# A graph kernel's second block scatters changes into a bias-filled table, and its base rows are made in the last dense pass

### Which function is being tuned?

```python
N, E, C, H = 50000, 25000, 64, 4           # nodes, edges, channels, heads
def _gatv2(x, src, dst, ea, Wl, Wr, We, att, bias):
    xl = (x @ Wl).reshape(N, H, C)
    ...
    alpha = a / denom[dst]                 # softmax over the edges of a node, self loop included
    out = jax.ops.segment_sum(xl[src] * alpha[:, :, None], dst, num_segments=N)
    return out.mean(axis=1) + bias
...
h = jnp.maximum(_layernorm(x, axis=-1), 0.0)
residual = h
for i in range(2):                         # the two blocks
    t = jax.nn.relu(_graph_norm(h, ...))   # per channel, over all nodes
    h = _gatv2(t, src, dst, ea, Wl[i], Wr[i], We[i], att[i], gat_bias[i])
x = x + h + residual
h = jnp.maximum(_layernorm(x, axis=-1), 0.0)
x = x + mlp_layer(h, ...)                  # edge MLP, segment mean, node MLP
```

### What does the change do?

The second block no longer makes base rows for all nodes: `gat_base` is called for the first block alone, and it and the first block's scattered rows leave the first bias out (it is put into the second norm's coefficients through `shift`, one load and two small operations more). The second block's scatter writes change plus bias into a table DY, which the SP queue fills with the bias during the first block's logits; MEAN is zeroed during the second block's logits, in the same way. In the first block ScalarE copies the rows out for the scatter instead of VectorE. The pass h2 becomes `dense_final`: it loads T[1], T[0], DY and x, makes the base rows of T[1] on TensorE (transpose, relu on ScalarE, product with the mean weights) and adds all. Scaling and relu are one operation of VectorE there; GpSimd adds T[0] and DY and centres. Its steps are unrolled. Some loads of the setup move from the first dense pass to a point behind it, on the ACT queue, and the first block's setup waits for them.

```diff
+            with programs(nc) as (block, held):
+                gather_edges(nc, block, held, m, 0)
+                with ExitStack() as parts:
+                    setup_scratch(nc, block, held, a, m, parts)
+                    setup_edges(nc, block, held, m, parts)
+                    gat_weights(nc, block, held, m, weights, parts)
+                meet(nc, held, "setup", block.tensor, block.scalar, block.vector)
+                norm_coefficients(nc, block, held, m, "gn0", a["gn_weight"][0:1, :], a["gn_bias"][0:1, :], a["gn_mean_scale"][0:1, :])
+                meet(nc, held, "norm0", block.tensor, block.scalar, block.vector)
+                gat_base(nc, block, held, m)
+                meet(nc, held, "base0", block.sync, block.tensor, block.scalar, block.vector)
+                gat_logits(nc, block, held, a, m, 0, m["DY"], weights[1]["biasb"])
+                meet(nc, held, "logits0", block.sync, block.tensor, block.scalar, block.vector)
+                gat_softmax(nc, block, held, m, 0)
+                meet(nc, held, "softmax0", block.sync, block.tensor, block.scalar, block.vector, block.gpsimd)
+                gat_values(nc, block, held, m, 0, m["T"][1])
+            m.update(weights[1])
+            with programs(nc) as (block, held):
+                gather_edges(nc, block, held, m, 1)
+                table_stats(nc, block, held, m, 1)
+                meet(nc, held, "stats1", block.tensor, block.scalar, block.vector)
+                norm_coefficients(nc, block, held, m, "gn1", a["gn_weight"][1:2, :], a["gn_bias"][1:2, :], a["gn_mean_scale"][1:2, :],
+                                  shift=a["gat_bias"][0:1, :])
+                meet(nc, held, "norm1", block.sync, block.tensor, block.scalar, block.vector)
+                gat_logits(nc, block, held, a, m, 1, m["MEAN"], None)
+                meet(nc, held, "logits1", block.sync, block.tensor, block.scalar, block.vector)
+                gat_softmax(nc, block, held, m, 1)
+                meet(nc, held, "softmax1", block.sync, block.tensor, block.scalar, block.vector, block.gpsimd)
+                gat_values(nc, block, held, m, 1, m["DY"])
         with programs(nc) as (block, held):
-            dense_norm(nc, block, held, m, "h2", [a["x"], m["T"][2], m["T"][0]], m["XA"], m["H2"], stats=False)
+            dense_final(nc, block, held, a, m)
...
+def setup_scratch(nc, block, held, a, m, ctx):
...
+    @block.scalar
+    def _(act):
+        for to, of in loads:
+            act.dma_start(to, of).then_inc(m["fetched"], 16)
...
+        dve.wait_ge(m["fetched"], m["fetches"])
...
-                    nc.vector.tensor_tensor(
-                        Y[k][0:p, q * SUB:q * SUB + t, :], banks[4 + u % 4][0:p, 0:t * C].rearrange("p (t c) -> p t c", c=C),
-                        m["biasb"][0:p, :].unsqueeze(1).to_broadcast([p, t, C]), ALU.add).then_inc(out, 1)
+                    nc.vector.tensor_copy(Y[k][0:p, q * SUB:q * SUB + t, :],
+                                          banks[4 + u % 4][0:p, 0:t * C].rearrange("p (t c) -> p t c", c=C)).then_inc(out, 1)
...
+            def clear(i):
+                at = slice(i * COLS, min((i + 1) * COLS, GRID))
+                if at.start < GRID:
+                    sp.dma_start(grid_view(table)[:, at, :], FILL[:, 0:at.stop - at.start, :]).then_inc(cleared, 16)
+                elif at.start < GRID + COLS:
+                    sp.dma_start(table[P * GRID:N, :], FILL[0:TAIL, 0, :]).then_inc(cleared, 16)
+
...
+        if onward:
+            @block.scalar
+            def _(act):
+                for c in range(NCH):
+                    act.wait_ge(mixed, c + 1)
+                    if c >= 2:
+                        act.wait_ge(scattered[c % 2], 16 * CT * (c // 2))
+                    nc.scalar.activation(OE[c % 2][:, :, :], row_bank[c % 2][:, 0:CT * C].rearrange("p (t c) -> p t c", c=C),
+                                         ACT.Copy).then_inc(out, 1)
 
...
+def dense_final(nc, block, held, a, m):
+
+    stage = "df"
+    with ExitStack() as ctx:
+        def bufs(name, n, *shape):
+            return [ctx.enter_context(nc.sbuf_tensor(f"{stage}_{name}{k}", [P, *shape], F32)) for k in range(n)]
+
+        X, T0, T1, DY, CEN, SQ, OUT = [bufs(n, 2, SUP, C) for n in ("sum", "first", "second", "change", "centred", "squares", "out")]
...
+        @block.sync
+        def _(sp):
+            for s in range(STEPS):
+                (p, t), k = shape(s), s % 2
+                if s >= 2:
+                    sp.wait_ge(turned, NB * (s - 1))
+                    sp.wait_ge(joined, s - 1)
+                sp.dma_start(T1[k][0:p, 0:t, :], of(m["T"][1], s)).then_inc(loaded[k], 16)
+                if s >= 2:
+                    sp.wait_ge(added, s - 1)
+                    sp.wait_ge(centred, s - 1)
+                    sp.wait_ge(sum_stored[k], 16 * (s // 2))
+                for to, table in ((T0, m["T"][0]), (DY, m["DY"]), (X, a["x"])):
+                    sp.dma_start(to[k][0:p, 0:t, :], of(table, s)).then_inc(loaded[k], 16)
+            for k in range(2):
+                sp.wait_ge(stored[k], 16 * (STEPS // 2))
+                sp.wait_ge(sum_stored[k], 16 * (STEPS // 2))
+
+        @block.tensor
+        def _(pe):
+            def turn(s, u):
+                k, q = s % 2, u - NB * s
+                pe.wait_ge(loaded[k], 64 * (s // 2 + 1))
+                if u >= 4:
+                    pe.wait_ge(hidden, u - 3)
...
+            def mix(s, u):
+                pe.wait_ge(hidden, u + 1)
+                if u >= 4:
+                    pe.wait_ge(summed, u - 3)
...
+        @block.gpsimd
+        def _(pool):
+            def join(s):
+                (p, t), k = shape(s), s % 2
+                pool.wait_ge(loaded[k], 64 * (s // 2 + 1))
+                nc.gpsimd.tensor_tensor(T0[k][0:p, 0:t, :], T0[k][0:p, 0:t, :], DY[k][0:p, 0:t, :], ALU.add).then_inc(joined, 1)
+
+            def centre(s):
+                (p, t), k = shape(s), s % 2
+                pool.wait_ge(meaned, 2 * s + 2)
+                if s >= 2:
+                    pool.wait_ge(scaled, s - 1)
+                nc.gpsimd.tensor_tensor(CEN[k][0:p, 0:t, :], X[k][0:p, 0:t, :],
+                                        R[k][0:p, 1, 0:t].unsqueeze(2).to_broadcast([p, t, C]), ALU.add).then_inc(centred, 1)
+
+            join(0)
+            for s in range(STEPS):
+                if s + 1 < STEPS:
+                    join(s + 1)
+                centre(s)
+
+        @block.vector
+        def _(dve):
+            def add(s):
+                (p, t), k = shape(s), s % 2
+                dve.wait_ge(joined, s + 1)
+                x = X[k][0:p, 0:t, :]
+                nc.vector.tensor_tensor(x, x, T0[k][0:p, 0:t, :], ALU.add).then_inc(added, 1)
+                dve.wait_ge(added, s + 1)
+                for u in units(s):
+                    at = (u - NB * s) * SUB
+                    n = 1 if s == NSUP else SUB
+                    dve.wait_ge(mixed, u + 1)
+                    x = X[k][0:p, at:at + n, :]
+                    nc.vector.tensor_tensor(x, banks[4 + u % 4][0:p, 0:n * C].rearrange("p (t c) -> p t c", c=C), x,
+                                            ALU.add).then_inc(summed, 1)
+
+            def mean(s):
+                (p, t), k = shape(s), s % 2
+                r = R[k]
+                dve.wait_ge(summed, units(s)[-1] + 1)
+                nc.vector.tensor_reduce(r[0:p, 0, 0:t], X[k][0:p, 0:t, :], AX, ALU.add).then_inc(meaned, 1)
+                dve.wait_ge(meaned, 2 * s + 1)
+                nc.vector.tensor_scalar(r[0:p, 1, 0:t], r[0:p, 0, 0:t], -1.0 / C, None, ALU.mult).then_inc(meaned, 1)
+
...
+            def scale(s):
+                (p, t), k = shape(s), s % 2
+                dve.wait_ge(rooted, s + 1)
+                nc.vector.reciprocal(R[k][0:p, 3, 0:t], R[k][0:p, 3, 0:t]).then_inc(inverted, 1)
+                dve.wait_ge(inverted, s + 1)
+                if s >= 2:
+                    dve.wait_ge(stored[k], 16 * (s // 2))
+                nc.vector.scalar_tensor_tensor(OUT[k][0:p, 0:t, :], CEN[k][0:p, 0:t, :], 0.0,
+                                               R[k][0:p, 3, 0:t].unsqueeze(2).to_broadcast([p, t, C]),
+                                               ALU.max, ALU.mult).then_inc(scaled, 1)
+
+            for s in range(STEPS):
+                add(s)
+                mean(s)
+                if s:
+                    scale(s - 1)
+                variance(s)
+            scale(NSUP)
+
+        @block.scalar
+        def _(act):
+            def hide(s):
+                p, w = (C, TAIL) if s == NSUP else (P, W)
+                for u in units(s):
+                    act.wait_ge(turned, u + 1)
+                    if u >= 4:
+                        act.wait_ge(mixed, u - 3)
+                    nc.scalar.activation(HC[u % 4][0:p, 0:w], banks[u % 4][0:p, 0:w], ACT.Relu, bias=AB[0:p, 1:2],
+                                         scale=AB[0:p, 0:1]).then_inc(hidden, 1)
+
```

(209 more changed lines are left out.)

209 lines of the change are left out of this document (105 added, 104 removed).

### Where does the old version spend its time?

How to read it: one execution, slowest core, us unless ns; L and a number is a source line. 1 busy time by engine, 2 the same in 40 slices (tenths; PEclk the granted TensorE clock), 3 DMA queues, 4 the chain that set the end, 5 groups by cost and what they waited for, 6 DMA issues and landing times. The chain is left out here.

```text
span 2898.5 us, 26245 instructions
## 1 busy us (share of the span) xinstructions
PE 1670.0 (58%) x6568; PEld 910.1 (31%) x6568; DVE 1244.0 (43%) x1625; ACT 756.9 (26%) x1078; POOL 1741.4 (60%) x1691
## 2 busy tenths in 40 slices
PE   2347987662878545799762788500045543334976
PEld 2346332220333235633221233200012223333655
DVE  8843432116555343344215555369711123332556
ACT  3324653331000002466431000012222221111544
POOL 7677777770577677777770477734577747773000
PEclk7678998886898777999886899855566665556987
DMA  7446111120444295611111444268622210112547
GB/s 247 163 164 244 37 35 32 31 30 19 135 135 132 75 365 191 231 38 39 33 32 22 123 134 132 89 275 340 273 50 53 52 30 26 31 34 95 204 152 268
DMA packets 152817, 347.07 MB, mean 120 GB/s; under 512 B 48504, under 2 KB 73664, under 8 KB 152600
## 3 DMA queue, kind: packets, MB, share of 16 engines
q1 hardware_dynamic: 75740, 180.84, 18.7%
q10 hardware_dynamic: 23884, 106.04, 10.0%
q0 software_dynamic: 53104, 59.19, 8.7%
HBM read 239.15 MB, written 112.59 MB: 121 GB/s over the span
## 5 line engine op out<-in xcount | busy, mean ns | idle before, releaser
L884 POOL DMA_INDIRECT edge_channels<-table_x,gidx x800 | 765.8, 957 | 278.8 <-issue 265.4
L1267 POOL DMA_INDIRECT table_x<-gv_out,sidx x400 | 393.1, 983 | 318.9 <-DVE gv_out L1241 200.3
L1196 PE MATMUL bank<-gv_weighted,wout 128*64 128x512 f32 x400 | 218.4, 673 | 89.2 <-DVE gv_weighted L1226 88.9
L1318 PE MATMUL bank<-ident,eh_gathered 128*128 128x128 f32 x200 | 48.0, 385 | 358.6 <-DMA eh_gathered<-table_h,gidx 358.5
L1267 POOL DMA_INDIRECT table_mean<-em_out,sidx x200 | 201.8, 1009 | 87.9 <-issue 61.7
L957 PE MATMUL bank<-edge_channels,wself 128*128 128x512 f32 x400 | 240.2, 733 | 0.2
L1043 DVE SCALAR_TENSOR_TENSOR gl_apart<-bank,gl_self 128x512 f32<-128x512 f32 x200 | 138.3, 692 | 224.8 <-PE bank L965 224.8
L1293 POOL DMA_INDIRECT eh_gathered<-table_h,gidx x200 | 188.8, 944 | 70.0 <-issue 62.4
L965 PE MATMUL bank<-gl_difference,wedge 80*128 80x512 f32 x400 | 198.2, 618 | 0.0
L1034 DVE TENSOR_TENSOR gl_difference<-edge_channels,gl_destination 64x512 f32<-64x512 f32 x100 | 68.3, 683 | 293.1 <-ACT gl_destination L998 293.1
L1438 PE MATMUL bank<-w2a,em_summed 65*128 65x65 f32 x400 | 91.8, 421 | 175.4 <-DVE em_summed L1412 175.4
(11 more groups left out here) (201 smaller groups left out, 3269.7 us busy)
## 6 DMA issues: line engine op xcount, KB each, us to landing
gv_alpha<-alpha_row SPq DMA_DIRECT2D x400, 128.0 KB
h_sum<-in_x SPq DMA_DIRECT2D x26, 960.0 KB, 6.6
gb_rows<-table_x ACTq DMA_DIRECT2D x26, 960.0 KB, 7.5
table_x<-gb_next ACTq DMA_DIRECT2D x26, 960.0 KB, 9.4
h_more<-table_x SPq DMA_DIRECT2D x26, 960.0 KB, 8.6
edge_channels<-table_x,gidx POOLq DMA_INDIRECT x800
table_x<-h_out ACTq DMA_DIRECT2D x13, 960.0 KB, 4.1
ts_rows<-table_x ACTq DMA_DIRECT2D x13, 960.0 KB, 8.5
```

The lines of the kernel that those rows point to most:

```text
L884: pool.indirect_dma_start(m["HT"][:, at:at + C], None, table[:, :], bass.IndirectOffsetOnAxis(ap=m["gidx"][:, t, side:side + 1], axis=0)). ...
L1196: last = nc.tensor.matmul(unit_bank[c % 2][0:C, :], m["wout"][:, f, :], V[c % 2][:, f, :], start=f == 0, stop=f == 1)
L1267: pool.indirect_dma_start(table[:, :], bass.IndirectOffsetOnAxis(ap=m["sidx"][:, t:t + 1], axis=0), OE[k][:, j, :], None, bounds_check=N - ...
```

### How long did it take before?

| | us |
|---|---|
| measured, median of 3 | 2899.67 (2898.66 to 2903.07) |
| profiled execution: own time / span | 2900.32 / 2898.5 |
| busy POOL / PE / DVE / ACT | 1741.4 / 1670.0 / 1244.0 / 756.9 |
| first gather of the second block | 1017.60 |
| last scatter of the second block issued | 1879.82 |
| last relu of the pass h2 starts | 2091.74 |

### What happened to the run time?

New time over old: 1.0244, so slower.

The changed kernel takes 2973.03 us (2965.96 to 2975.09) against 2901.08 us for the kernel before on the same chip: a ratio of 1.0244, 95% interval [1.0224, 1.0264], 72 us slower. The profiled execution took 2975.09 us, its span is 2973.4 us.

A forecast was written before the change was run, and what follows sets the result against it. GpSimd's gathers were taken to bound the second block, a full VectorE and a longer load chain the last dense pass. Both blocks gave 0, the last pass about +50 us: 2950 us, range 2920 to 2985; slower 89%.

The forecast's parts named there:

- the second block would gain nothing: Second block: gathers keep one per 1.25 to 1.29 us whatever the traffic, so taking the base pass out is worth 0.
- the first block would hide its later setup: First block: setup waits perhaps 20 us for its own loads, but the logits catch up with the gathers: 0.
- The case for a faster kernel: Last pass at 403 GB/s takes 191 us plus fill, first dense pass gives 10 us: about 2885 us; faster 6%.
- About +50 us for the last pass: Last dense pass: base rows return where nothing hides them; 212 us becomes 250 to 275 us, about +50 us.
- 19 us a step: Last dense pass: expected length of one step, 250 to 275 us in all.
- VectorE would stay as full as before: Last dense pass: VectorE has 15 to 16 us a step, as full as before, when busy 56.7 of 60 us.
- a longer chain up to the next load: Last dense pass: load, join, previous step's centre, square, hide, mix, add, store, then that buffer's next load; 19 us a step expected.
- Five adds from PSUM at about 3 us: Last dense pass, VectorE per step: five adds from PSUM take about 3 us.
- The scaling on VectorE at 2 to 3.4 us: Last dense pass, per step: the scaling that was GpSimd's takes VectorE 2 to 3.4 us.
- the one add at 3.4 us: Last dense pass, VectorE per step: one add of 3.4 us instead of two.
- 15 to 16 were forecast: Last dense pass: VectorE's work per step, adds, reductions, scaling and small operations together, comes to 15 to 16 us.

### Why was the prediction right in its sign and range, and what it missed?

**Main cause.** The change moved the base rows of all nodes (norm and relu of T[1], times the mean weights) from the second block, where they cost nothing, into the last dense pass, where nothing hides them, and wrote that pass in an order that makes each load wait for the one before it. The kernel became 72 us slower (2901.1 to 2973.0 us). In the traces the pass grew by 75 us (217.5 to 292.6 us from the last scatter to the next stage's first gather); no other stage changed by more than 3.3, and they cancel. With TensorE ending the mixes (products) of a step before it turns (transposes) the next, and GpSimd centring a step before it joins the next (adds its T[0] and DY), the same operations and bytes took 2935.1 us: the two orders cost 38 of the 72 us. With the base rows left out as well it took 2901.7 us, the level of the kernel before (2902.2 beside it): the rows themselves cost the other 33. The split depends on which is taken away first: with the base rows out and the order kept it was 2961.1 us, 12 us, and the order then 59.

**That the second block would gain nothing: right.** Its first gather to first scatter took 604.67 us before and 604.96 after, with 31 gathers in 40 us in both where the base pass lay or had lain. With the pass put back beside the changed kernel's gathers, into an unread table, the time stayed, 2974.6 us.

**That the first block would hide its later setup: right.** VectorE stands idle 26.85 us until the moved loads are in (20 were forecast), and the second block's first gather still comes at 1014.30 us, 3 us earlier than before.

**The case for a faster kernel, 403 GB/s in the last pass and 10 us from the first dense pass, rid of its small loads: not taken.** The last pass ran at some 303 GB/s. The first gather of the first block starts at 132.66 us after and 132.89 before; the small loads were not on its path.

**About +50 us for the last pass: right in kind, too small in size, and for reasons that only half held.** The term that was mis-sized is the pass, forecast at 19 us a step and 250 to 275 us in all. From the last scatter to its last operation it took 286 us, where it took 212. A step is 19.78 us against 14.38 before, which over 13 steps is 70 us more; start and end take 29 us against 25. Of the 24 us by which +50 fell short, the steps are 10, and start and end, for which 262 us in all leaves 15, are 14.

That 19 us a step came near is in part luck. Two reasons stood behind it. One was that VectorE would stay as full as before, with traffic at 336 GB/s close behind: it was busy 45 of 60 us, and with T[1] loaded in the first two steps only, five tables in place of six, the time was 2974.6 us, no shorter. This step of the prediction failed: neither VectorE nor the traffic set the pace, but the wait of each load for the one before it.

The other was a longer chain up to the next load: load, join, centring of the step before, square, relu, product, add, store, and then the next load of that buffer. That the chain counts held, but it was followed to the wrong load. The buffer of a load is free again two steps later; the centring of the step before already frees the other buffer, so the loop closes after one step. In the changed kernel's trace a load is issued at 2001.95 us, 0.06 us after a centring ends, and lands at 2011.7; the next load leaves at 2020.73. And a second link was not seen: TensorE's list runs across steps, so that the last mixes of a step, and with them its centring, lie behind the next step's turns and load. With GpSimd's order alone altered the time was 2976.9 us, no shorter; with both altered 2935.1. How much TensorE's order alone would give is not shown.

**Five adds from PSUM at about 3 us: right.** They take 5 x 0.555 = 2.8 us a step in the changed kernel. On a full VectorE that is about what the base rows cost: 16.84 us a step with both orders altered and 14.35 with the base rows left out as well, 2.5 us in each of 13 steps, 32 us.

**The scaling on VectorE at 2 to 3.4 us: too low, and the one add at 3.4 us: too high.** The add took 2.15 us. The scaling takes 4.98 us in the mean. The two errors largely cancel, which is luck: VectorE's work came to 14.9 us a step, where 15 to 16 were forecast. The scaling starts 0.2 us behind GpSimd's centring and ends about one length of its own after it; where it ran apart from GpSimd's operations, in the run without base rows, it took 2.16 us. The Trainium skill, in "SBUF — State Buffer", section "SBUF: two separate sides", says that a VectorE operation with two SBUF inputs and a GpSimd operation that reads SBUF lock a shared port pair: whichever starts first holds it for its whole instruction, and the other waits. The trace agrees, with 5.22 us beside GpSimd's centring and 2.16 apart.

### What carries over to other kernels?

Work beside a stage that a steady issue of gathers bounds can be free, as the base pass was here: before moving it, look at what bounds the place that it leaves and at what hides it where it goes. In a double-buffered pass, follow each engine's program order across the step boundary: one operation of the next step, placed ahead of the last of this step, makes the buffer's release wait for the next load; here, then, neither two buffers nor a sixth fewer bytes helped. The Trainium skill's "DMA: Bandwidth & Descriptors", section "Rules for kernel authors", advises to issue a transfer early and wait late; here the trace shows the loads issued 9 us after the landing before them, and two reordered loops gave back 38 us.

### What was not expected of the hardware?

A scalar-tensor-tensor of 128x1920 f32 on VectorE took 5.22 us when it started 0.2 us behind a GpSimd operation of 3.40 us, and 2.16 us apart from it. Even a 128x30 operation of VectorE (the scaling of the squares' sum, L1452 in the run with both orders altered) took 2.06 us beside GpSimd's join, and 0.18 us in the changed kernel, where it ran apart from it (L1453); the join itself took 6.18 in place of 4.25 us, having started while the scalar-tensor-tensor still ran. In the runs with both orders altered, where VectorE is busy 59.4 of 60 us, some 5 us of each step are then such waiting, an estimate from these differences (5.22 - 2.16 and 2.06 - 0.18). The kernel before waited in the same way:

```profile
1995.51 3.40 POOL L512 TENSOR_TENSOR h_scaled<-h_centred,h_rows 128x1920 f32<-128x1920 f32 x1 [0.75 <-DVE h_rows L479]
1995.93 5.00 DVE L459 TENSOR_TENSOR h_sum<-h_sum,h_more 128x1920 f32<-128x1920 f32 x1 [0.50 <-DMA h_more<-table_x]
```

The first of a step's two adds took 5.00 us beside GpSimd's scaling, where a second one, apart from it, took 2.16 (at 2058.62 us). So the 3.4 us that the prediction took over for one add was a mean of adds that waited and adds that did not.
